# Causal mask of the score tiles: a TensorE product, or GpSimd's affine select on the exponentials

## The diff under test

- The score tiles get no mask product. Instead GpSimd sets masked exponentials in PR to zero with an affine select, on 128 partitions x 4 heads x 16 queries, 64 times. The weighted sum of a diagonal tile waits for that as well (`cut_done`).
- An affine select has the same numbers on every core. So each core now lays out its keys moved by c - 7 places: place n holds token n + c - 7, query i of the core sees the places up to 8i + 7. The first 7 - c places hold token 0 as a stand-in, and a column `real` of zeros and ones sets their values and their ones in V to zero. The mask product of the maxima stays.
- GpSimd's splits move into units 2, 3 and 4 (3, 3 and 4 of them), ahead of the cuts of the same unit.
- The model that sets the order has other costs.

```diff
@@ 
+DIAGONAL = [s for s, (u, g, j, kt) in enumerate(STEPS) if first_block(j, kt) == kt]
+CUT_INDEX = {s: n for n, s in enumerate(DIAGONAL)}
+SPLITS = 2 + 2 * FT
+SPLITS_IN = {2: 3, 3: 3, 4: SPLITS - 6}
@@
+def pool_order():
+    order, n = [], 0
+    for u, (g, j) in enumerate(ORDER):
+        order += [("split", n + i) for i in range(SPLITS_IN.get(u, 0))]
+        n += SPLITS_IN.get(u, 0)
+        order += [("cut", s) for s in DIAGONAL if STEPS[s][0] == u]
+    return order
@@ schedule
-    change = 0.105
+    change = 0.095
     hop = 0.19
+    cut = 0.45
...
-            ready = exp_end[pv] + hop
+            ready = exp_end[pv] + hop + (cut + hop) * (pv in CUT_INDEX)
...
-        if last == "pv" and kind != "pv":
+        if (last == "pv") != (kind == "pv"):
             t["pe"] += change
...
-                    cost, work = 0.005 + 0.000417 * e[4] + 0.107 * diagonal, 0.065 + 0.00104 * e[4]
+                    cost, work = 0.016 + 0.000417 * e[4] + 0.123 * diagonal, 0.065 + 0.00104 * e[4]
...
-            t["pe"] = start + 0.003 + 0.000417 * cols + 0.03 * (first_block(j, kt) == kt)
+            t["pe"] = start + max(0.016 + 0.000417 * cols, 0.095)
...
-            t["pe"] = start + 0.063 + 0.00167 * STEP * blocks_of(j, kt)
+            t["pe"] = start + 0.006 + 0.00167 * STEP * blocks_of(j, kt)
@@ scores, on TensorE
-                diagonal = b == kt
-                out = PS[:, SBANK + s % SRING, 0:blocks * HG * STEP]
-                last = nc.tensor.matmul(out, KP[:, g, kt * P:(kt + 1) * P],
-                                        QB[:, g, b:b + blocks, :, :].rearrange("p b h i -> p (b h i)"),
-                                        start=True, stop=not diagonal)
-                if diagonal:
-                    last = nc.tensor.matmul(out[:, 0:HG * STEP], identb, maskb[:, MKEYS:MKEYS + HG * STEP],
-                                            start=False, stop=True)
-                last.then_inc(st_ready, 1)
+                nc.tensor.matmul(PS[:, SBANK + s % SRING, 0:blocks * HG * STEP], KP[:, g, kt * P:(kt + 1) * P],
+                                 QB[:, g, b:b + blocks, :, :].rearrange("p b h i -> p (b h i)"),
+                                 start=True, stop=True).then_inc(st_ready, 1)
@@ weighted, on TensorE
                 pe.wait_ge(exp_done, s + 1)
+                if s in CUT_INDEX:
+                    pe.wait_ge(cut_done, CUT_INDEX[s] + 1)
@@ v_copy, on ScalarE
+                if k == 1:
+                    act.wait_ge(pack_loaded, 16)
+                    nc.scalar.activation(V[:, 0, :, 0:D], values[:, 0, :, :], ACT.Copy, scale=const("real"))
+                    first = 1
@@ on GpSimd
-            nc.gpsimd.memset(V[:, :, :, D:VW], 1.0).then_inc(v_ones, 1)
+            nc.gpsimd.memset(V[:, 1:, :, D:VW], 1.0).then_inc(v_ones, 1)
...
+            pool.wait_ge(pack_loaded, 16)
+            nc.gpsimd.tensor_copy(V[:, 0, :, D:VW], const("real").unsqueeze(1).broadcast_to([P, H, 1])
+                                  ).then_inc(v_ones, 1)
...
-            for n in range(2 + 2 * FT):
-                split(n)
+            def cut(s):
+                u, g, j, kt = STEPS[s]
+                pool.wait_ge(exp_done, s + 1)
+                q0 = P - STEP * blocks_of(j, kt)
+                edge = PR[:, s % PRING, :, q0:q0 + STEP]
+                nc.gpsimd.affine_select(out=edge, in_=edge, pattern=[[0, HG], [CORES, STEP]], base=CORES - 1,
+                                        channel_multiplier=-1, compare_op=ALU.is_ge,
+                                        fill=0.0).then_inc(cut_done, 1)
+            for kind, n in pool_order():
+                if kind == "cut":
+                    cut(n)
+                else:
+                    split(n)
@@ inputs of core c
+        token = np.maximum(np.arange(T) + c - (CORES - 1), 0)
+        last_place = CORES * np.arange(ROWS) + CORES - 1
...
+            "real": (row[:, None] >= CORES - 1 - c),
...
-            "x": lay(np.concatenate([x[own], x])),
+            "x": lay(np.concatenate([x[own], x[token]])),
+            "cos": lay(cos[:, token]),
+            "sin": lay(sin[:, token]),
```

More of the change, by code:

```diff
@@ L43 @@
 for _name, _n in (("ident", P), ("wk", 2 * C), ("bk", 2), ("wq", 2 * C), ("wv", C), ("bq", 2), ("head_rows", HG),
-                  ("cosq", ROWS), ("sinq", ROWS),
+                  ("cosq", ROWS), ("sinq", ROWS), ("real", 1),
                   ("bv", 1), ("scales", 4 * FT)):
@@ L224, in block_kernel @@
         pack = sb("pack", [P, PACKED])
-        maskb = sb("maskb", [P, MKEYS + HG * STEP + P], bf16)
+        maskb = sb("maskb", [P, MKEYS + P], bf16)
         wo = sb("wo", [P, C])
@@ L326, in block_kernel @@
         st_ready, exp_done, pv_done, o_copied = sem("st_ready"), sem("exp_done"), sem("pv_done"), sem("o_copied")
+        cut_done = sem("cut_done")
         rec_ready = sem("rec_ready")
@@ L413, in _ @@
         def _(pe):
-            ident, identb = const("ident"), maskb[:, MKEYS + HG * STEP:]
+            ident, identb = const("ident"), maskb[:, MKEYS:]
             def x_turn(k):
@@ L575, in weighted @@
                 pe.wait_ge(exp_done, s + 1)
+                if s in CUT_INDEX:
+                    pe.wait_ge(cut_done, CUT_INDEX[s] + 1)
                 if s == 0:
-                    pe.wait_ge(v_ones, 1)
+                    pe.wait_ge(v_ones, 2)
                 elif kt == 0:
@@ L652, in v_copy @@
                 act.wait_ge(v_proj, k)
-                tiles = slice(TPC * (k - 1), TPC * k)
-                nc.scalar.activation(V[:, tiles, :, 0:D],
-                                     PS[:, banks(k) + 2, :].rearrange("p (t h d) -> p t h d", h=H, d=D),
+                first = TPC * (k - 1)
+                values = PS[:, banks(k) + 2, :].rearrange("p (t h d) -> p t h d", h=H, d=D)
+                if k == 1:
+                    act.wait_ge(pack_loaded, 16)
+                    nc.scalar.activation(V[:, 0, :, 0:D], values[:, 0, :, :], ACT.Copy, scale=const("real"))
+                    first = 1
+                nc.scalar.activation(V[:, first:TPC * k, :, 0:D], values[:, first - TPC * (k - 1):, :, :],
                                      ACT.Copy).then_inc(v_copied, 1)
@@ L788, in _ @@
                 k_low_part(k)
+            pool.wait_ge(pack_loaded, 16)
+            nc.gpsimd.tensor_copy(V[:, 0, :, D:VW], const("real").unsqueeze(1).broadcast_to([P, H, 1])
+                                  ).then_inc(v_ones, 1)
+            pool.wait_ge(v_ones, 2)
             pool.wait_ge(k_low, NCH)
@@ L1063 @@
         "wo": lay(WoT),
-        "cos": lay(cos),
-        "sin": lay(sin),
         "bo": lay(np.asarray(L0_attn_bo)[None, :]),
@@ L1075 @@
         own = slice(c, T, CORES)
-        last_key = CORES * np.arange(ROWS) + c
+        token = np.maximum(np.arange(T) + c - (CORES - 1), 0)
+        last_place = CORES * np.arange(ROWS) + CORES - 1
         query = row // (HG * STEP) * STEP + row % STEP
-        after = np.arange(MKEYS)[None, :] > last_key[query][:, None]
-        after_diagonal = np.tile(row[:, None] > last_key[:STEP][None, :], (1, HG))
+        after = np.arange(MKEYS)[None, :] > last_place[query][:, None]
         parts = {
@@ L1085 @@
             "cosq": np.tile(cos[:, own] * scale, (2 * H, 1)), "sinq": np.tile(sin[:, own] * scale, (H, 1)),
+            "real": (row[:, None] >= CORES - 1 - c),
         }
         in_maps.append({
-            "x": lay(np.concatenate([x[own], x])),
+            "x": lay(np.concatenate([x[own], x[token]])),
+            "cos": lay(cos[:, token]),
+            "sin": lay(sin[:, token]),
             "pack": lay(np.concatenate([parts[n] for n in PACK], 1)),
-            "maskb": lay(np.concatenate([np.where(after, LOWEST, 0.0), np.where(after_diagonal, LOWEST, 0.0),
-                                          np.eye(P)], 1), ml_dtypes.bfloat16),
+            "maskb": lay(np.concatenate([np.where(after, LOWEST, 0.0), np.eye(P)], 1), ml_dtypes.bfloat16),
             **shared,
```

## The computation

```python
q = x @ Wq.T + bq; k = x @ Wk.T + bk; v = x @ Wv.T + bv      # each to (b, H, t, D)
q = q * cos + _rotate_half(q) * sin
k = k * cos + _rotate_half(k) * sin
scores = jnp.einsum('bhqd,bhkd->bhqk', q, k) / sqrt(D)
scores = scores + jnp.triu(jnp.full((t, t), -jnp.inf), k=1)
attn = jax.nn.softmax(scores, axis=-1)
out = jnp.einsum('bhqk,bhkd->bhqd', attn, v)                  # back to (b, t, C)
return out @ Wo.T + bo
...
h = silu(x @ w1.T * s1) * (x @ w2.T * s2)
h = gelu(h @ h1.T * sh1); h = gelu(h @ h2.T * sh2)
return h @ w3.T * s3
...
x = x + _layernorm(attention(_layernorm(x)))
x = x + _layernorm(ffn(_layernorm(x)))
```

## The kernel as it stood

| | before |
|---|---|
| time, median of 3 runs | 144.56 us (144.15 to 147.12) |
| span of the profiled execution, slowest core | 145.2 us (cores: 139.5 to 145.2) |
| TensorE products, busy | 121.2 us (83%), 1333 instructions |
| VectorE, busy | 88.4 us (61%) |
| ScalarE, busy | 71.7 us (49%) |
| GpSimd, busy | 50.0 us (34%), 48 instructions |
| exponentials | 96, from 41.5 us to 115.5 us |
| mask products of score tiles | 64, mean 203 ns each |

### One profiled run, no edit

How to read it: one execution, slowest core, us unless ns; L and a number is a source line. 1 busy time by engine, 2 the same in 40 slices (tenths; PEclk the granted TensorE clock), 3 DMA queues, 4 the chain that set the end, 5 groups by cost and what they waited for, 6 DMA issues and landing times.

```text
span 145.2 us, 3395 instructions; the slowest of 8 cores (139.5 to 145.2 us)
## 1 busy us (share of the span) xinstructions
PE 121.2 (83%) x1333; PEld 85.6 (59%) x1333; DVE 88.4 (61%) x191; ACT 71.7 (49%) x167; POOL 50.0 (34%) x48
## 2 busy tenths in 40 slices
PE   6518279687888799999999999999999875999950
PEld 2113045356746455676687676777777642999940
DVE  4480495589688876875777677675535335533123
ACT  3223071957842146628627837853746640668210
POOL 8741053204920007999999930000003002000010
PEclk9995955999999968999999999999999999999998
DMA  4889994022499889800000000000000000000001
GB/s 114 153 101 238 229 228 112 0 54 55 96 213 207 190 217 348 274 5 0 5 0 5 0 2 5 0 5 0 7 0 5 0 5 2 0 0 0 0 5 36
DMA packets 7714, 10.58 MB, mean 73 GB/s; under 512 B 849, under 2 KB 4434, under 8 KB 7698
## 3 DMA queue, kind: packets, MB, share of 16 engines
q1 hardware_dynamic: 7698, 10.36, 29.6%
HBM read 7.07 MB, written 0.13 MB: 50 GB/s over the span
## 4 chain that ended last, share of the span: by engine, by line
PE 55%; issue 16%; DVE 12%; DMA 8%; ACT 3%; SPq 3%; POOL 1%; POOLq 1%; DVEq 0%; ACTq 0%
PE PS L565 15%; PE PS L518 13%; PE PS L582 11%; DMA X<-in_x 8%; DVE mpart L965 4%; PE PS L457 4%; PE PS L530 3%; PE PS L521 2%; PE PS L569 2%; ACT XN L668 1%; PE PS L431 1%; DVE mx L965 1%; DVE QB L973 1%; PE PS L535 1%; SPq L347 1%
## 5 line engine op out<-in xcount | busy, mean ns | idle before, releaser
L722 ACT ACTIVATE PR<-PS 128x512 f32<-128x512 f32 (+3 forms) x96 | 40.5, 477 | 33.5 <-PE PS L569 25.6
L965 DVE TENSOR_REDUCE mpart<-PS 128x1 f32<-128x1024 f32 (+3 forms) x32 | 31.5, 1020 | 8.2 <-PE PS L518 7.9
L565 PE MATMUL PS<-QB,KP 128*128 128x512 f32 (+3 forms) x96 | 32.8, 405 | 0.0
L518 PE MATMUL PS<-KP,QB 128*128 128x512 f32 (+1 forms) x80 | 27.0, 418 | 2.1 <-DVE mpart L965 0.8
L819 POOL TENSOR_TENSOR rstd<-var,nhalf 128x1 f32<-128x1 f32 (+1 forms) x5 | 2.9, 587 | 53.9 <-DVE var L924 53.9
L582 PE MATMUL PS<-PR,V 128*9 128x128 f32 (+7 forms) x768 | 20.9, 242 | 0.3 <-ACT PR L722 0.3
L565 PEld LDWEIGHTS PS<-QB,KP 128*128 128x128 f32 x96 | 18.4, 202 | 1.3
L518 PEld LDWEIGHTS PS<-KP,QB 128*128 128x128 f32 x80 | 13.7, 195 | 6.7 <-issue 1.4
L582 PEld LDWEIGHTS PS<-PR,V 128*9 128x9 f32 x768 | 14.7, 90 | 4.2 <-ACT PR L722 2.1
L965 DVE TENSOR_REDUCE mx<-PS 128x1 fp32r<-128x256 f32 (+3 forms) x16 | 13.0, 822 | 4.4 <-PE PS L521 4.2
L569 PE MATMUL PS<-maskb 128*128 128x64 bf16 x64 | 12.8, 203 | 0.0
(11 more groups left out here) (110 smaller groups left out, 178.5 us busy)
## 6 DMA issues: line engine op xcount, KB each, us to landing
h<-in_h SPq DMA_DIRECT2D x2, 1024.0 KB, 9.2
KP<-Khigh SPq DMA_DIRECT2D x12, 128.0 KB, 2.4
X<-in_x SPq DMA_DIRECT2D x4, 256.0 KB, 7.8
cos<-in_cos SPq DMA_DIRECT2D x4, 256.0 KB, 9.5
sin<-in_sin SPq DMA_DIRECT2D x4, 256.0 KB, 9.5
KP<-Klow SPq DMA_DIRECT2D x6, 128.0 KB, 2.4
KP<-Khigh SPq DMA_DIRECT2D x8, 64.0 KB, 2.0
w<-in_w SPq DMA_DIRECT2D x1, 512.0 KB, 5.8
```

The costliest lines, as they stand in the source:

```text
L518: last = nc.tensor.matmul(tile[:, at:at + width], queries, KP[:, g, k0 + at:k0 + at + width], start=True, stop=not diagonal)
L565: last = nc.tensor.matmul(out, KP[:, g, kt * P:(kt + 1) * P], QB[:, g, b:b + blocks, :, :].rearrange("p b h i -> p (b h i)"), start=True, ...
L722: nc.scalar.activation(PR[:, s % PRING, :, q0:P].rearrange("p h (b i) -> p b h i", i=STEP), PS[:, SBANK + s % SRING, 0:blocks * HG * STEP] ...
L965: nc.vector.tensor_reduce(dst, tile[:, 0:keys], AX.X, ALU.max).then_inc(ring_used, 1)
```

## Timing with the edit

New time over old: 1.054, so slower.

| | before | after |
|---|---|---|
| time, median of 4 runs | 145.84 us (144.15 to 148.34) | 151.96 us (151.54 to 154.87) |
| ratio after / before | | 1.054, 95% interval 1.049 to 1.059 |
| span of the profiled execution, slowest core | 145.2 us | 149.8 us (cores: 144.8 to 149.8) |
| TensorE products, busy | 121.2 us | 124.0 us |
| GpSimd, busy | 50.0 us, 48 instructions | 65.1 us, 113 instructions |

The last three rows are read on every core from the starts of three kinds of instruction: the exponentials, the weighted sums, the feed-forward products.

A forecast was written before the change was run, and what follows sets the result against it. The prediction took gapless TensorE to bound the attention units from about 60 to 116 us. From 144.56 us it took 5.4 for masks, added 0.6 for the last cut and 2 for split waits: 141.8 us, range 139.0 to 145.5.

The forecast's parts named there:

- TensorE has no gaps from 60 to 116 us, so what leaves it shortens the end: Attention units: TensorE busy ten of ten microseconds at clock 1.00, ScalarE 6.05, VectorE 5.12; so removed TensorE work shortens the end.
- A mask costs 0.085 us in the mean, 5.4 us in all: Score tiles: dropping 64 mask products from TensorE, at 0.085 us each in the mean, takes off 5.4 us.
- the 0.12 that the prediction had read: Score product of 448 columns: 0.33 us with its mask, about 0.21 without, so a mask costs up to 0.12 us.
- half the price: Small tiles, and where weighted sums follow: a mask estimated at half of the up to 0.12 us.
- A cut takes 0.5 us and adds 0.6 us in the last unit: GpSimd's select between exponential and weighted sum: 0.5 us, hidden by TensorE's lag except in the last unit, about 0.6 us.
- TensorE waits some 2 us behind the splits: Four splits (11.1 us) ahead of unit 4's cuts: TensorE waits some 2 us there and in the units before together.
- The sum holds the masks, the last cut and the wait behind the splits, and nothing else: Whole kernel: 144.56 less 5.4 for masks, plus 0.6 for the last cut and 2 for waits, gives 141.8 us.
- its 587 ns: GpSimd's smallest operations in the profile before, at 587 ns; the basis for putting a cut at 0.5 us.
- The strongest way to the other side: Last three units: 24 cuts at 0.8 us make GpSimd the pace; with 5 us split waits, 148 us; over 2% slower: 0.13.

## Looking back

### Why the prediction was wrong

The prediction was 141.8 us, 2% faster; the kernel became 5.4% slower (ratio 1.054, interval 1.049 to 1.059).

**The main cause.** The mask's new place made GpSimd an engine whose program order matters, and two things in that order came too late.

- The reciprocal roots of the first half's layer norm stood behind all 64 cuts and behind a scaling of 1.26 us. The root was due at about 108.3 us and ran at 115.55; TensorE waited 3.8 us for what hangs on it, and the clock was low behind that. Putting the two roots between the cuts (and the step of VectorE between them a place earlier) took the ratio from 1.054 to 1.017 (146.92 us beside 144.4) with the splits untouched, and from 1.020 to 0.984 with the splits moved as well: 3.6 to 3.7% of 144.4 us, some 5.3 us. 4.5 us of it stand in the handover, from the last weighted sum to the first product of the feed-forward part (12.8 against 8.3 us).
- Four splits of 2.8 us ahead of the fifth unit's cuts kept a weighted sum waiting for 2.3 us on every core, and on six of the eight the granted clock was 0.78 to 0.83 in the ten microseconds around it. Moving two of them took the ratio from 1.054 to 1.020, and from 1.017 to 0.984: 3.3 to 3.4% of 144.4 us, some 4.8 us; in the ten microseconds in which the hole had been, the clock was then 1.00 on all cores.

With both out, the same change makes the kernel 1.6% faster (0.984, 0.974 to 0.993). 1.054 is that gain and those two losses. The three ratios with an interval are known to 0.005 to 0.010, so that each share can be off by 1 to 2 us. The kernel before with nothing but GpSimd held until the 94th of 96 exponentials took 152.6 us beside 144.4, so a late root makes it slow without any other part of the change; how much isn't the same question there, since in that order two score tiles also stand behind what hangs on the root.

The Trainium skill, Perfetto Trace Analysis, section Tensor Engine Instruction, says that GpSimd, like ScalarE and VectorE, is strictly first in, first out. The trace agrees: an operation of 0.57 us whose input had been there for 7 us ran only when the cuts and the scaling ahead of it were done.

**Point by point.**

- *TensorE has no gaps from 60 to 116 us, so what leaves it shortens the end.* Right for the attention: with the mask products merely left out it shrank from 73.1 to 70.0 us. But it looked only at where the mask products are, not at what else hangs on the engine that takes the mask over.
- *A mask costs 0.085 us in the mean, 5.4 us in all.* The mechanism was right and the size off: with the mask products left out the attention was 3.1 us shorter, 0.048 for each mask, and the time 2.1 us (142.2 and 142.5 beside 144.3 and 144.6). Beside three wide tiles it was 0.10 each, close to the 0.12 that the prediction had read (1.07 us down to 0.78). Three narrow tiles with what follows took 0.70 us with the masks and 0.70 without. I had given the narrow ones half the price; on these it was nothing. The traces show what paced these: the third started at 107.06 us, right behind the exponential that freed its bank at 107.01, and with the masks at 109.47 us, behind the exponential that ended at 109.38. Whether all narrow tiles are paced so wasn't read.
- *A cut takes 0.5 us and adds 0.6 us in the last unit.* It takes 0.255 us. The last weighted sum waits 0.31 us for it, half of the 0.6, and with both faults out the attention is as short as without any mask.
- *TensorE waits some 2 us behind the splits.* The wait was 2.3 us at one place (2.6 with a short one), right in place and size. What failed is that a wait was priced by its length: taking it out won 4.8 us. Two cores of the kernel after had the wait and kept a clock of 1.00 in the ten microseconds around it; their attention took 72.6 and 72.8 us. On the six others the clock was 0.78 to 0.83 and the attention took 74.0 to 76.8 us, since TensorE was slower for a while after it was busy again. With both faults out it took 70.1 to 70.9 us on all eight.
- *The sum holds the masks, the last cut and the wait behind the splits, and nothing else.* This is the step with the largest miss: nothing in it stood for the roots, which cost 5.3 us. The splits cost 2.8 us more than their 2, the masks saved 2.3 us less than their 5.4, and the last cut cost nothing that shows; together that is 9.8 us, about what the forecast was off. The roots alone, or the other misses without them, would have been enough to turn the sign. The group of GpSimd's roots was in the page before, read only for its 587 ns. Its other column said that GpSimd had idled 53.9 us ahead of them for VectorE's variance. The roots were prompt because of that idle time, and the change filled it.
- *The strongest way to the other side* (24 cuts at 0.8 us each setting the pace, with waits behind the splits, 148 us) named the wrong pace: GpSimd was idle for 33.4 us ahead of its cuts, and busy for 3.82 of the ten microseconds from 100 to 110 us. Even that case was 4 us short.

**What stays open.** How the 5.3 us of the roots divide between the 3.8 us wait and the clock behind it. Why the clock fell behind the same wait of 2.3 us on six cores and not on two. What the splits' 4.8 us hold beyond the 3.0 to 4.6 us by which the attention shrank. The two runs that moved the roots also moved one step of VectorE; its share wasn't measured apart.

### What to carry to other kernels

When work moves to an idle engine, list everything else that engine still has to do in program order, and for each item when its input is there and who waits for it: a root of 0.57 us behind 64 short operations cost 5.3 us, more than twice the 1.6% that the whole idea gave. Put rare, short, urgent operations between the new ones, and long ones that nobody needs yet behind the last urgent one; with the first half's roots moved and two of the splits put behind all cuts, but ahead of the roots of the second half, the attention was 3.4 us shorter and the rest 4 us longer, and the time stayed at 146.9 us. With these two splits behind those roots the ratio was 0.984. Price a hole in TensorE's work by more than its length: here 2.3 us of waiting cost 4.8, as the slowest core sets the time and the clock fell on most of them.

### What the runs showed of the hardware

- An affine select on GpSimd of 128 partitions x 64 elements took 254 to 272 ns in the kernel after, less than half of its power function on 128 x 1 (560 ns in the mean of four), where its operations on 512 elements took 1.3 to 1.5 us.
- The granted clock behind a hole differed from core to core. Around the same wait of 2.3 us it was, over ten microseconds, 1.00 on two cores, 0.83 on five and 0.78 on one. In the handover, with waits of 3.8 and 0.9 us, the 13 or 14 warming products of 512 columns took 4.28 to 5.97 us on the eight cores of the kernel after; in the kernel before, with waits up to 0.8 us there, they took 2.97 to 3.19 us on six cores and 4.78 and 4.87 us on two. The Trainium skill, TensorE: Matmul & The Clock Gate, section What's actually happening, has an idle TensorE at 1.2 GHz and a busy one at 2.4 GHz; the granted clocks between the two levels here (0.78 over ten microseconds) are means over a stretch with both.
- In the kernel with both faults out the waits between the last weighted sum and the warming products are short (0.6 us), and yet 14 warming products took 5.86 us on the slowest core, at a granted clock of 0.70 from 110 to 120 us; on another core of the same execution 14 took 3.19 us. So short waits didn't keep the clock up on every core; what decides between the two isn't settled.
